# Reordering the start, the gates and the final stage of a vision tower on eight cores: products, biases and scalings moved along the engines' orders

## The diff under test

- Token preamble: the last of the eight side products goes straight from VectorE into the product's operand, with no copy by ScalarE; ScalarE copies features out ahead of weight splitting; the last block's store is issued ahead of the third block's reads; the value weights' low part is computed after the barrier, behind the first image's operand.
- Class directions: of the work between barrier and first image only the direction product stays; the turning and half of the class product go behind the first image's turning, the other half behind head 0, and the copies and the output weights' scaling behind head 2.
- First image: gain and bias of the norm are applied by VectorE as it copies the turned tokens; GpSimd's multiplication and addition move to slot 7.
- Second norm: its result goes to another tile than its input, so that GpSimd's addition of the output bias stands behind the turning and not ahead of the normalisation.
- Attention on VectorE: the scaling of a finished group of heads stands behind the maxima, ahead of the copy of the turned probabilities.
- Image 2's 16 gates: from slots 13 to 15 of image 3 to slots 13 to 19; from slot 16 on these stand in the final stage.
- Products whose result nobody reads are put on TensorE: 2 (last image 3) ahead of each turning of the second norm, 12 ahead of the last output product.
- A few slots of the first image's projections, of a key scaling and of the last output projection are moved.

```diff
@@ -181,43 +181,53 @@
                                          self.w_t[:, 1 - which, c, :], start=(c == 0), stop=(c == PAIRS - 1))
         last.then_inc(self.directions_done, 1)
-    def tensor(self, pe):
+    def tensor(self, pe, part):
         mm, psum, wt, blocks = self.nc.tensor.matmul, self.psum, self.wt, self.blocks
-        self.direction(1)
-        for c in range(PAIRS):
-            mm(psum[2][0:HEADS, 0:1], blocks[:, 2, c, :], self.ones[:, :], start=(c == 0), stop=(c == PAIRS - 1))
-        for c in range(PAIRS):
-            last = mm(psum[0][0:HEADS, 0:DIM], blocks[:, 3, c, :], wt.wo[:, c, :], start=(c == 0), stop=(c == PAIRS - 1))
-        last.then_inc(self.class_done, 1)
-        pe.wait_ge(self.directions_ready, 1)
-        for c in range(LC):
-            for which in range(2):
-                lo = (2 * c + which) * HEADS
-                last = self.nc.tensor.transpose(psum[1][:, lo:lo + HEADS], self.directions[:, which, c * P:(c + 1) * P],
-                                                wt.ident[0:HEADS, 0:HEADS])
-        last.then_inc(self.turned, 1)
-    def scalar(self, act):
-        act.wait_ge(self.class_done, 1)
-        self.nc.scalar.activation(self.wt.wo[:, :, :], self.wt.wo[:, :, :], ACT.Copy,
-                                  scale=self.wt.unscale[:, 1:2]).then_inc(self.wo_scaled, 1)
-    def vector(self, dve):
+        half = PAIRS // 2
+        if part == 0:
+            self.direction(1)
+        if part == 1:
+            pe.wait_ge(self.directions_ready, 1)
+            for c in range(LC):
+                for which in range(2):
+                    lo = (2 * c + which) * HEADS
+                    last = self.nc.tensor.transpose(psum[1][:, lo:lo + HEADS], self.directions[:, which, c * P:(c + 1) * P],
+                                                    wt.ident[0:HEADS, 0:HEADS])
+            last.then_inc(self.turned, 1)
+        if part in (1, 2):
+            for c in range((part - 1) * half, part * half):
+                last = mm(psum[7][0:HEADS, 0:DIM], blocks[:, 3, c, :], wt.wo[:, c, :], start=(c == 0), stop=(c == PAIRS - 1))
+        if part == 2:
+            for c in range(PAIRS):
+                last = mm(psum[7][0:HEADS, DIM:DIM + 1], blocks[:, 2, c, :], self.ones[:, :], start=(c == 0),
+                          stop=(c == PAIRS - 1))
+            last.then_inc(self.class_done, 1)
+    def scalar(self, act, part):
+        if part == 3:
+            act.wait_ge(self.class_done, 1)
+            self.nc.scalar.activation(self.wt.wo[:, :, :], self.wt.wo[:, :, :], ACT.Copy,
+                                      scale=self.wt.unscale[:, 1:2]).then_inc(self.wo_scaled, 1)
+    def vector(self, dve, part):
         copy, psum, wt = self.nc.vector.tensor_copy, self.psum, self.wt
-        dve.wait_ge(self.directions_done, 2)
-        copy(self.directions[:, :, :].rearrange("p a n -> p (a n)"), psum[7][0:HEADS, :]).then_inc(self.directions_ready, 1)
-        dve.wait_ge(self.class_done, 1)
-        copy(wt.scc[:, :], psum[2][0:HEADS, 0:1]).then_inc(self.copied, 1)
-        copy(wt.z[:, :], psum[0][0:HEADS, 0:DIM]).then_inc(self.copied, 1)
-        dve.wait_ge(self.turned, 1)
-        copy(wt.w[:, :, UC:UC + 2 * HEADS],
-             psum[1][:, 0:2 * LC * HEADS].rearrange("p (c n) -> p c n", c=LC)).then_inc(self.copied, 1)
-    def wait_copied(self, eng):
-        eng.wait_ge(self.copied, 3)
+        if part == 0:
+            dve.wait_ge(self.directions_done, 2)
+            copy(self.directions[:, :, :].rearrange("p a n -> p (a n)"), psum[7][0:HEADS, :]).then_inc(self.directions_ready, 1)
+        if part == 1:
+            dve.wait_ge(self.turned, 1)
+            copy(wt.w[:, :, UC:UC + 2 * HEADS],
+                 psum[1][:, 0:2 * LC * HEADS].rearrange("p (c n) -> p c n", c=LC)).then_inc(self.copied, 1)
+        if part == 3:
+            dve.wait_ge(self.class_done, 1)
+            copy(wt.z[:, :], psum[7][0:HEADS, 0:DIM]).then_inc(self.copied, 1)
+            copy(wt.scc[:, :], psum[7][0:HEADS, DIM:DIM + 1]).then_inc(self.copied, 1)
+    def wait_copied(self, eng, n):
+        eng.wait_ge(self.copied, n)
 def preamble_program(nc, psum, wt, ins, tokens, cls):
...
@@ -341,9 +352,16 @@
             for k in range(BLOCKS):
                 sp.wait_ge(turning_ready, k + 1)
                 tokens.store(sp, k)
+                if k == BLOCKS - 1:
+                    for q in range(4):
+                        tokens.spread(sp, k - 1, q, True)
                 sp.wait_ge(tokens.stored, 16 * (k + 1))
-                for q in range(4 if k < BLOCKS - 1 else 2):
-                    tokens.spread(sp, k, q, True)
+                if k < BLOCKS - 2:
+                    for q in range(4):
+                        tokens.spread(sp, k, q, True)
+            for q in range(2):
+                tokens.spread(sp, BLOCKS - 1, q, True)
         @block.scalar
         def _(act):
@@ -445,13 +463,12 @@
             split_high(0)
             features_out(0)
             place(2, 1)
+            features_out(1)
             split_high(1)
-            features_out(1)
             place(3, 0)
-            place(3, 1)
             features_out(2)
+            features_out(3)
             split_high(2)
-            features_out(3)
             act.wait_ge(tokens.stored, 16 * BLOCKS)
             for q in (2, 3):
                 tokens.spread(act, BLOCKS - 1, q, True)
...
@@ -671,6 +690,17 @@
                 if k >= 2 and i == 0:
                     dve.wait_ge(placed, 2 * LC * (k - 1))
                 upto(mark)
+                if (k, i) == (BLOCKS - 1, 1):
+                    dve.wait_ge(clear_act, 1)
+                    dve.wait_ge(clear_pool, 2)
+                    dve.wait_ge(clear_dve, 1)
+                    hs = slice(k * WIDE, (k + 1) * WIDE)
+                    for g in range(LC):
+                        rows = slice(g * NST, (g + 1) * NST)
+                        tt(cp[rows, i, hs, :].rearrange("p h (c g a) -> p h c g a", c=NC, g=LC)[:, :, :, g, :],
+                           u[rows], v[rows], ALU.subtract).then_inc(placed_dve, 1)
+                    return
                 tt(side[k % 2][:, i, :, :, :], u, v, ALU.subtract).then_inc(side_ready, 1)
                 reader[n] = side_ready, 2 * k + i + 1
@@ -796,7 +826,6 @@
             class_vectors()
             split_low(0)
             split_low(1)
-            split_low(2)
         @block.gpsimd
         def _(pool):
...
@@ -881,8 +910,8 @@
 FIRST_FRONT = [("xt", -3, "dve"), ("k00", -1, "act"), ("k01", -1, "act"), ("qt0", 0, "dve"), ("qt1", 0, "dve"),
-               ("u", 1, "dve"), ("rs0", 1, "dve"), ("v00", 1, "dve"), ("kt0", 2, "dve"), ("v01", 3, "dve"),
-               ("kt1", 3, "dve"), ("k10", 4, "act"), ("k11", 5, "act"), ("qt2", 6, "dve"), ("qt3", 6, "dve"),
+               ("u", 1, "dve"), ("rs0", 1, "dve"), ("kt0", 2, "dve"), ("v00", 2, "dve"), ("v01", 3, "dve"),
+               ("kt1", 4, "dve"), ("k10", 5, "act"), ("k11", 5, "act"), ("qt2", 6, "dve"), ("qt3", 6, "dve"),
                ("v10", 7, "dve"), ("rs1", 8, "dve"), ("v11", 8, "dve"), ("kt2", 9, "dve"), ("kt3", 10, "dve")]
 NEXT_FRONT = [("lc", -4, "act"), ("xt", -4, "dve"), ("k00", -3, "act"), ("k01", -2, "act"), ("qt0", 2, "dve"),
...
@@ -898,12 +927,14 @@
 RK_SLOTS = [(0, 6)] + [(0, 9)] * (BATCHES - 1)
 RQ_SLOTS = [(2, 10)] + [(5, 12)] * (BATCHES - 1)
-SCALE_SLOTS = [(1, 7)] + [(2, 10)] * (BATCHES - 1)
+SCALE_SLOTS = [(1, 7)] + [(3, 10)] * (BATCHES - 1)
 LC_SLOTS = [10] + [11] * (BATCHES - 1) + [None]
 LC_MAX_SLOT, LC_EXP_SLOT, LC_SUM_SLOT = -4, -3, -2
 STATS_SLOT, NORM_SLOT, AFFINE_SLOT = PRE_SLOTS = (-10, -7, -6)
+FIRST_AFFINE_SLOT = 7
+CLASS_SLOTS = {0: 2, 2: 3}
 FIRST_SLOT, FILL = -3, 3
 FRONT_SHIFT = 8
@@ -932,14 +963,16 @@
 _wo = [(t, c) for t in range(TT) for c in range(PAIRS + 1)]
 WO_PARTS = [{6: _wo[0:3], 7: _wo[3:8], 8: _wo[8:13], 9: _wo[13:]}] * (BATCHES - 1) + [
-    {1: _wo[0:6] + _wo[9:11], 3: _wo[11:13], 5: _wo[13:15] + _wo[6:9] + _wo[15:]}]
+    {1: _wo[0:6] + _wo[9:11], 2: _wo[11:13], 3: _wo[13:15], 5: _wo[6:9] + _wo[15:]}]
 NORM2_SLOTS = [10] * (BATCHES - 1) + [7]
 GATE_SLOTS = [{13: (0,), 14: (1,), 15: (2,), 16: (3,), 17: (4,), 18: (5, 6), 19: (7,), 20: (8,), 21: (9,), 22: (10, 11),
                23: (12, 13), 24: (14, 15)}] * (BATCHES - 2) + [
-    {13: range(0, 5), 14: range(5, 10), 15: range(10, MI)}, {10: range(0, MI)}]
+    {13: (0,), 14: (1,), 15: (2,), 16: range(3, 7), 17: range(7, 10), 18: range(10, 13), 19: range(13, MI)}, {10: range(0, MI)}]
 ROWS_FROM = 10
+SPARE_Z2, SPARE_LAST = [2] * (BATCHES - 1) + [3], 12
 def schedule():
...
@@ -976,7 +1013,8 @@
     for slot in range(HEADS):
         if slot < AV_LAG:
             order.append(("attention", BATCHES, slot))
-        order += [("back", BATCHES - 2, HEADS + slot), ("back", BATCHES - 1, slot), ("gates", BATCHES - 1, slot),
+        order += [("back", BATCHES - 2, HEADS + slot), ("back", BATCHES - 1, slot),
```

(82 more changed lines are left out.)

## The computation

```python
def layer(x, cls_tok, ...):                   # per image: 256 tokens of 256, and one class token
    h = 2 * einsum('chn,hnl->chl', C * B, exp(log_dA * arange(256))).real   # the tokens, from x as C
    h = concatenate([cls_tok, h], axis=1)     # 257 rows
    xn = ln_w * layernorm(layernorm(h)) + ln_b
    q, k, v = xn @ Wq, *split(xn @ Wkv, 2)    # 16 heads of 64
    q, k = rmsnorm(q, q_gamma), rmsnorm(k, k_gamma)
    h = h + (softmax(q @ k.T) @ v) @ Wo
    s = layernorm(h) @ Win + bin_             # 64 channels
    g = einsum('btmh,mh->btm', relu(s[..., None] * W1 + b1), W2) + b2       # 16 inner terms each
    return h + g @ Wout + bout
```

## Baseline

| what | before |
|---|---|
| time, median of 3 (lowest to highest) | 382.37 us (380.77 to 383.06) |
| profiled execution: time, span of the slowest core | 382.84 us, 381.0 us |
| spans of the eight cores | 374.7 to 381.0 us |
| busy: PE / DVE / ACT / POOL | 303.9 / 290.5 / 239.6 / 129.1 us |
| chain that ended last: PE / DVE / issue / ACT / POOL | 41% / 22% / 10% / 8% / 2% of the span |

### One profiled run, no edit

One profiled execution on the slowest core, in us unless ns is written; L12 is line 12 of the kernel. 1 busy time (PEld: TensorE's weight loads), 2 busy tenths in 40 slices (PEclk: granted clock), 3 DMA queues, 4 the chain that ended last, 5 costly groups with the idle time before them and its releaser, 6 DMA issues.

```text
span 381.0 us, 8617 instructions; the slowest of 8 cores (374.7 to 381.0 us)
## 1 busy us (share of the span) xinstructions
PE 303.9 (80%) x3158; PEld 226.0 (59%) x3158; DVE 290.5 (76%) x867; ACT 239.6 (63%) x620; POOL 129.1 (34%) x114
## 2 busy tenths in 40 slices
PE   2794566797996799789879888888998899969832
PEld 1794462354654577567657666665866678846511
DVE  5799987433779878987785899798669997875465
ACT  4796380241867768866536988784589885594123
POOL 6599960334091251640343055034115300100020
PEclk9999988985889999999989999999999999989965
DMA  6992022600000000000000000000000000000000
GB/s 169 286 322 85 10 66 86 66 2 1 0 2 2 1 3 2 2 0 3 2 0 2 1 3 2 2 1 29 2 1 3 2 0 3 32 0 2 0 28 29
DMA packets 9105, 11.86 MB, mean 31 GB/s; under 512 B 4820, under 2 KB 7128, under 8 KB 8936
## 3 DMA queue, kind: packets, MB, share of 16 engines
q1 hardware_dynamic: 8920, 11.28, 11.0%
q10 hardware_dynamic: 144, 0.03, 0.0%
HBM read 9.21 MB, written 2.10 MB: 30 GB/s over the span
## 4 chain that ended last, share of the span: by engine, by line
PE 41%; DVE 22%; issue 10%; ACT 8%; POOL 2%; DVEq 0%; POOLq 0%; ACTq 0%
PE bank L1442 9%; DVE i_scaled L1717 4%; PE bank L1392 4%; PE bank L1407 4%; PE bank L1456 4%; PE bank L1465 4%; PE bank L1378 3%; DVE i_pt L1732 3%; PE bank L1513 3%; DVE i_g L1937 2%; ACT i_e L1585 2%; DVE i_ss L1862 2%; ACT i_pt L1601 2%; PE bank L180 1%; DVE turning L1910 1%
## 5 line engine op out<-in xcount | busy, mean ns | idle before, releaser
L1585 ACT ACTIVATE i_e<-bank,i_nb,i_rq 128x256 f32<-128x256 f32 x128 | 71.3, 569 | 3.1 <-DVE i_scaled L1717 2.9
L1717 DVE TENSOR_SCALAR_CACHE_REDUCE i_scaled<-bank,i_nrq,i_nru 128x256 f32<-128x256 f32 x128 | 64.2, 538 | 1.4 <-PE bank L1378 1.4
L1601 ACT ACTIVATE i_pt<-bank 128x512 f16<-128x512 f32 x64 | 38.7, 604 | 29.1 <-PE bank L1392 29.1
L1442 PE MATMUL bank<-k_w,i_xnt 128*128 128x512 f16 x192 | 50.7, 404 | 7.2 <-DVE i_xnt L1807 6.3
L1732 DVE TENSOR_TENSOR i_pt<-bank,i_pt 128x512 f16<-128x512 f32 x64 | 44.0, 688 | 14.4 <-ACT i_pt L1601 14.1
L1337 POOL TENSOR_TENSOR i_rk<-i_ss,k_half 128x16 f32<-128x16 f32 x8 | 23.2, 2906 | 82.7 <-DVE i_ss L1867 82.7
L1407 PE MATMUL bank<-i_v,i_pt 128*128 128x64 f16 x768 | 33.5, 194 | 21.4 <-DVE i_pt L1732 15.3
L1407 PEld LDWEIGHTS bank<-i_v,i_pt 128*128 128x128 f16 x768 | 27.3, 98 | 35.7 <-DVE i_pt L1732 28.6
L1392 PE MATMUL bank<-k_consts,i_e 128*128 128x128 f32 x256 | 41.0, 283 | 0.0
L1337 POOL TENSOR_TENSOR i_rq<-i_ss,k_half 128x16 f32<-128x16 f32 x8 | 23.3, 2917 | 39.1 <-DVE i_ss L1811 39.1
L1442 PEld LDWEIGHTS bank<-k_w,i_xnt 128*128 128x128 f16 x192 | 18.7, 103 | 27.4 <-ACT i_ce L1649 4.9
(11 more groups left out here) (273 smaller groups left out, 640.9 us busy)
## 6 DMA issues: line engine op xcount, KB each, us to landing
k_w<-wkv SPq DMA_DIRECT2D x2, 1024.0 KB, 15.5
d_w_t<-wqk_t SPq DMA_DIRECT2D x1, 2048.0 KB, 24.0
k_w<-wq SPq DMA_DIRECT2D x1, 1024.0 KB, 8.8
k_wo<-wo SPq DMA_DIRECT2D x1, 1024.0 KB, 26.0
tokens<-turning SPq DMA_DIRECT2D x4, 256.0 KB, 2.1
out<-x_all SPq DMA_DIRECT2D x4, 256.0 KB, 2.1
x_all<-tokens SPq DMA_DIRECT2D x16, 48.0 KB
t_ct<-x SPq DMA_DIRECT2D x1, 512.0 KB, 6.4
```

The lines of the kernel that those rows point to most:

```text
L1442: last = mm(bank[:, :], xnt16[:, i, c, t * P:(t + 1) * P], wt.w16[j][:, c, col:col + 512], start=(n == 0), stop=(n == 5))
L1585: run(e[h % EXP_BUFS][:, t, :], score_bank(b, h)[:, t * SEQ:(t + 1) * SEQ], ACT.Exp, scale=rq[b.parity][:, t, h:h + 1], bias=nb[:, t, h:h ...
L1601: run(pt[h % 2][:, 0, :, :].rearrange("p k q -> p (k q)"), psum[TURN_BANK][:, :], ACT.Copy).then_inc(s["phi_ready"], 1)
L1717: ts(scaled[t][:, :], score_bank(b, h)[:, t * SEQ:(t + 1) * SEQ], nrq[:, t, h:h + 1], nru[:, t, h:h + 1], ALU.mult, ALU.min, accum_out=nb[ ...
```

## Measured

The edit saved 4.8% of the run time.

The changed kernel took 362.5 and 365.4 us beside 382.7 us for the kernel before on the same chip: 0.952 of the time, 95% interval 0.943 to 0.961, or some 364 us.

The account below looks back on a forecast made before the run. The prediction took one long in-order pipeline, where savings at start and end arrive whole and inner ones only on the chain. Terms for start, inside and end sum to about 11 us: 371.5 us predicted, 366.5 to 377.0 us eight times in ten.

Parts of the forecast that it names:

- the start: Before the first image's turning: class product gone and barrier, direction product and tokens earlier, 3.6 + 2 us, counted as 5 us.
- the second norm: Inside the images: GpSimd's 1.24 us addition on the chain ahead of it, freed for two or three images, about 2 us.
- the gates: Image 2's gates leave the full slots 13 to 15, but the final stage gets them; counted as 1 us.
- the group scaling: Inside the images: 0.61 us on the chain, 16 times; done while VectorE waits for ScalarE, it returns 1.5 us.
- the end: Last stretch: the last addition, 1.25 us on the chain, goes; reader-less products bring part to 2.4 GHz, 1 us.
- the inner terms: Savings inside the images: GpSimd's addition about 2 us, the group's scaling 1.5 us, image 2's gates 1 us.
- The strongest way to the other side: Gates crowd the final stage, products and late class halves delay TensorE: 6 us lost against 5 gained, 383.5 us; slower 0.04.

## Looking back

### Why the forecast had the right direction and too small a size

The change made the kernel 18 us faster, from about 382 to about 364 us; the forecast was 11 us, from terms that add up to 11.75. Each part that it named paid: the start, the second norm, the gates, the group scaling and the end. By place the median core gained 5.7 us up to image 1's operand, 8.3 us between the images and 2.3 us at the end, of 17.0 us in all. What failed was the size of the inner terms, the second norm's above all. The forecast gave 4.5 us to the stretches between the images, each from the first addition of one image's output projection to that of the next, and they returned 8.3 us on the median core (68.44, 61.21 and 39.74 us became 65.11, 59.22 and 36.73 us). In the norm's term two costs of the old order stood at nothing: GpSimd's next work slows VectorE's normalisation, and the granted clock falls behind the longer wait.

**The start** was put at 5 us. The first operand is ready 7.2 us earlier on the median core (75.3 to 68.1 us), and 5.7 us of that are left at image 1's operand (120.7 to 115.0 us). In TensorE's order 3.6 us of it are the class product that went, and 1.9 us the earlier begin of the direction product. A further 1.6 us come from the granted clock, to which the forecast gave nothing here: the direction product took 5.08 to 5.30 us on six of eight cores before, and 3.61 us on seven after. So the step came out near its size, but in part by luck; no run undid the parts of the start one by one. GpSimd's gain and bias, moved to slot 7, stand on the first image's way: put in slot 3 they shortened that image by about 1.6 us, of which the next took back some 0.9 us.

**The second norm is where the forecast failed most.** It took GpSimd's 1.24 us addition as the price, about 2 us over the inner images. Measured, the new order (GpSimd's addition of the output bias behind the norm and its turning) is worth 3.0 us there, and a fall of the granted clock that went with the old one a further 1.65 us as a rule where it came:

- With the old order alone put back, the two stretches that hold image 0's and image 1's norm grew by 1.6 and 1.4 us. VectorE waited only 0.46 us for the addition. But GpSimd, freed by its own addition, began the next image's key scaling at the very moment VectorE began to normalise, and the two normalisations took 2.10 us instead of 0.69. The change made GpSimd wait for the norm, and that puts the scaling behind it; with this wait alone left out the two took 1.13 us and the stretch behind image 1 grew by 0.4 us. The Trainium skill, SBUF — State Buffer, section "Who interferes with whom", says that GpSimd and a VectorE tensor_scalar in a two-port mode take turns at a shared pair of ports, each for a whole instruction; the trace agrees as far as VectorE's side goes, with 2.10 us for two instructions beside two of GpSimd's that took 2.09 us.
- The long way to the norm left TensorE idle for 1.88 us ahead of the turning, and in the kernel before the granted clock then fell behind image 0's norm on all eight cores: the query projection of twelve matmuls took 2.47 to 2.77 us where it takes 1.47 us at 2.4 GHz. With order, products and gates undone together the fall came back on three cores of eight behind either norm and cost 1.65 us as a rule. In the changed kernel it came on none. Leaving out the reader-less products alone cost nothing inside (64.80 us against 65.11), so the early norm is enough there. With the products kept and the old order back, the projection took 1.47 us too, behind image 0's norm on the two cores whose granted clock was 1.00 there and behind image 1's on all eight; so the products alone may also be enough.

**Image 2's gates** were put at 1 us, net of what the final stage gets. The stretch that holds them became 3.0 us shorter on the median core (39.74 to 36.73 us). With the gates back in slots 13 to 15, and the norm's order and the products undone too, which alone did nothing there (36.74 and 36.55 us), it was 2.05 us longer on five cores and 3.2 us on three: the last maxima of image 3 began 20.2 us, not 17.9 us, after image 2's output addition, and on the three the granted clock also fell. So the gates' place is worth about twice what the forecast gave. Some 0.9 us more of the 3.0 us are not the gates', as the kernel before took 39.65 us or more even where its clock stayed full; they are left to the group scaling and the moved parts of the output projection, and the split stays open.

**The group scaling** was put at 1.5 us, and undone alone it cost 0.24, 1.13 and 0.17 us over the three stretches, 1.5 us. This step held in size; why most of it falls into one stretch no run shows.

**The end** was put at 2.25 us and gave 2.3 us (20.24 to 17.9 us). The addition that lay outright on the chain was worth 1.3 us when the order was undone, and the reader-less products 1.0 us: without them the last output product took 2.07 us instead of 1.13. This step held.

The median core gained 17.0 us and the slowest 17.3 us in the profiled executions (381.0 to 363.7 us), so the miss is not one of the slowest core alone. The forecast also took something off its sum because the terms might overlap, and some did: put back singly, the norm's old order and the old place of the group scaling cost 1.4 and 1.13 us in the stretch from image 1 to image 2, which the change as a whole had shortened by 2.0 us.

The strongest way to the other side, gates crowding the final stage and products holding up TensorE, did not happen: the stretch into the final stage grew shorter, and the products cost 0.3 us at most in one stretch.

### What to carry to other kernels

When an instruction leaves the path, price what runs next to it as well: here an addition of 1.25 us held its reader for only 0.46 us, while the work that GpSimd took up behind it stretched the reader threefold. Where TensorE waits at a norm, look at the durations of the matmuls behind the wait, core by core; the same matmuls at nearly twice their time (2.71 us for 1.47) are a cost of that wait. Of work moved out of crowded slots into a stage with waits, only a part comes back: 13 gate terms of 0.28 us each, 3.6 us by estimate, left the slots, and 2.05 us returned.

### What the hardware showed that was not expected

- VectorE's tensor_scalar on 128x256 fp32 took 0.69 to 0.74 us for two with no GpSimd work beside them and 2.09 to 2.10 us for two beside GpSimd's tensor_tensor on 128x512, which itself went from 2.04 to 2.09 us only: VectorE bore nearly all of it.
- After the same 1.88 us of idle TensorE's granted clock fell to the 1.2 GHz level on three cores and stayed at 2.4 GHz on five, behind either of two norms in one execution of one program; in the kernel before it fell on eight behind the first norm and on two behind the second.
